# Attention result gathered from three half-empty groups of 128 rows into 192 dense rows ahead of its projection

**Profile.** One profiled execution on the slowest core, in us unless ns is written; L12 is line 12 of the kernel. 1 busy time (PEld: TensorE's weight loads), 2 busy tenths in 40 slices (PEclk: granted clock), 3 DMA queues, 4 the chain that ended last, 5 costly groups with the idle time before them and its releaser, 6 DMA issues. The chain is left out here.

```text
span 1948.9 us, 40486 instructions
## 1 busy us (share of the span) xinstructions
PE 1787.3 (92%) x11628; PEld 1221.9 (63%) x11628; DVE 1243.2 (64%) x3509; ACT 1012.0 (52%) x2406; POOL 290.8 (15%) x448
## 2 busy tenths in 40 slices
PE   5799999999999999999999987779999999999996
PEld 3566667667667667667667743446666666666664
DVE  3366776666767767777677665337776665665653
ACT  1255455455555555555545553346655566666662
POOL 5210120120210211111112011010110000110010
PEclk9899999999999999999999997789999999999998
DMA  4212221221221231221222223023344333343331
GB/s 163 63 43 54 67 69 50 61 77 42 67 83 34 62 84 35 70 78 44 62 78 58 56 77 91 24 70 94 91 105 105 86 98 98 88 113 97 96 89 28
DMA packets 161301, 143.59 MB, mean 74 GB/s; under 512 B 32284, under 2 KB 136488, under 8 KB 161064
## 3 DMA queue, kind: packets, MB, share of 16 engines
q1 hardware_dynamic: 157448, 136.69, 26.2%
q0 software_dynamic: 2304, 4.79, 1.0%
q10 hardware_dynamic: 1440, 0.75, 0.1%
HBM read 82.79 MB, written 50.16 MB: 68 GB/s over the span
## 5 line engine op out<-in xcount | busy, mean ns | idle before, releaser
L985 ACT ACTIVATE prob<-sps 128x324 f32<-128x324 f32 (+1 forms) x1392 | 562.0, 440 | 370.9 <-PE sps L1408 292.5
L1255 DVE TENSOR_REDUCE mxh<-mps 108x1 f32<-108x324 f32 x1152 | 515.2, 486 | 274.7 <-PE mps L1448 272.8
L1448 PE MATMUL mps<-kpack,qpack 96*108 96x324 bf16 x1728 | 386.3, 293 | 17.0 <-PEq L137 5.2
L1408 PE MATMUL sps<-qpack,kpack 128*128 128x324 bf16 (+1 forms) x1344 | 364.6, 311 | 19.0 <-DMA qpack<-mT 6.8
L1448 PEld LDWEIGHTS mps<-kpack,qpack 96*108 96x108 bf16 x1728 | 213.4, 130 | 137.4 <-issue 37.2
L1429 PE MATMUL aps<-prob,v 128*32 128x324 f32 x2688 | 261.9, 455 | 2.3 <-issue 0.7
L1408 PEld LDWEIGHTS sps<-qpack,kpack 128*128 128x128 bf16 (+1 forms) x1344 | 145.0, 112 | 128.1 <-ACT prob L985 70.7
L1387 PE MATMUL lin<-yT,w 128*128 128x324 f32 x576 | 184.0, 450 | 11.8 <-ACT g L884 9.8
L1255 DVE TENSOR_REDUCE mxs<-mps 108x2 f32<-108x392 f32 x288 | 160.5, 557 | 15.9 <-PE mps L1448 12.8
L797 POOL CAST piece<-rest 128x324 bf16<-128x324 f32 x96 | 43.5, 453 | 754.7 <-DVE rest L1086 744.1
L1387 PEld LDWEIGHTS lin<-yT,w 128*128 128x128 f32 x576 | 102.4, 192 | 58.3 <-issue 27.6
(11 more groups left out here) (158 smaller groups left out, 2401.5 us busy)
## 6 DMA issues: line engine op xcount, KB each, us to landing
qpack<-scr_q SPq DMA_DIRECT2D x96, 243.0 KB, 3.3
kpack<-scr_k SPq DMA_DIRECT2D x96, 121.5 KB, 3.4
scr_q<-piece SPq DMA_DIRECT2D x32, 243.0 KB, 2.8
scr_k<-piece SPq DMA_DIRECT2D x32, 243.0 KB, 3.5
kpack<-scr_k SPq DMA_DIRECT2D x96, 81.0 KB, 3.1
bc<-rec_d SPq DMA_DIRECT2D x112, 60.8 KB, 2.4
scr_q<-piece SPq DMA_DIRECT2D x32, 162.0 KB, 3.0
scr_q<-piece SPq DMA_DIRECT2D x64, 81.0 KB, 2.7
```

The source lines that it names most:

```text
L985: nc.scalar.activation(prob[0:rows, slot, :], sps[0:rows, n % 2, 0:N], ACT.Exp, scale=SCALE).then_inc(att.exped.sem, 1)
L1255: nc.vector.tensor_reduce(dst, src, AX.X, ALU.max, negate=True).then_inc(att.mps.free["dve"].sem, 1)
L1408: mm(sps[0:rows, n % 2, 0:N], kpack[:, 4 * q + hd, k * att.rows:k * att.rows + rows], qpack[:, 4 * q + hd, :], start=True, stop=True).then ...
L1448: done = mm(bank[0:P, s * SC:s * SC + k1 - k0], qpack[0:6 * D, 4 * q + hd, t * P:(t + 1) * P], kpack[0:6 * D, 4 * q + hd, k0:k1], start=Tr ...
```

**Starting point.**

| what | value |
|---|---|
| device time, median of 3 | 1955.93 us (1950.13 to 1956.04) |
| span of the profiled execution | 1948.9 us |
| TensorE (PE) busy | 1787.3 us, 92% |
| VectorE (DVE) busy | 1243.2 us, 64% |
| ScalarE (ACT) busy | 1012.0 us, 52% |
| PE busy, 150 to 1230 us (first layer) | 1013.14 of 1080 us |
| PE busy, 1330 to 1930 us (second layer) | 581.22 of 600 us |
| `norm` on DVE, first layer, 128 x 972 | 16 of 1171 ns |
| `norm` on DVE, second layer, 128 x 648 and 128 x 324 | 16 of 827 ns, 16 of 488 ns |
| DVE waiting at the first layer's `norm` for the spread reciprocals | 37.5 us in 16 waits |
| ACT waiting to write `av` until the second layer's `norm` is done | 31.9 us in 15 waits |

**Computes.**

```python
attn = jax.nn.softmax(jnp.einsum('bhqd,bhkd->bhqk', q, k) * scale, axis=-1)
out = jnp.einsum('bhqk,bhkd->bhqd', attn, v)
out = out.transpose(0, 2, 1, 3).reshape(B, N1, C)
out = out[:, :N, :]
return out @ W_proj + b_proj
...
x_attn = jnp.einsum('bhqk,bhkd->bhqd', attn, v)
y2 = jnp.concatenate([x_mlp, x_attn], axis=-1)
yg = jnp.einsum('becn,bnf->becf', dispatch, y2)
o = jnp.einsum('becf,of->beco', yg, w2) + b2
```

**Patch.** The 16 useful rows of each head are gathered by 12 transfers from `av` into `dense`: groups 0 and 1 fill the 128 rows of its first half, group 2 the first 64 rows of its second. SyncE issues them right after the denominators. The reciprocals are spread in the dense layout by 3 transfers instead of 4. `norm` is one instruction of 128 x 648 in either layer. The projection contracts over 128 and 65 rows; row 65 is a row of ones that carries the first layer's bias. ScalarE writes `av` again as soon as the denominators and the gather have been read from it.

```diff
 sp.dma_start(dsm[:, :], av[D:128:32, :, :]).then_inc(att.den_in.sem, 16)
+if att is one:
+    front.emptied(sp, i - 1, "proj4_1")
+else:
+    sp.wait_ge(att.normed.sem, att.normed.at(j - 1, 1))
...
+for q in range(GROUPS):
+    for hd in range(4):
+        p = HALFWAY * (q % 2) + D * hd
+        sp.dma_start(dense[p:p + D, q // 2, :], av[32 * hd:32 * hd + D, q, :]).then_inc(att.gathered.sem, 16)
...
-for hd in range(4):
-    n = 32 if hd == 0 and att is one else D
-    sp.dma_start(bc[32 * hd:32 * hd + n, :, :], rec_d[hd].partition_broadcast(n)).then_inc(att.bc_in.sem, 16)
+for q in range(GROUPS):
+    p = HALFWAY * (q % 2)
+    sp.dma_start(bc[p:p + HALFWAY, q // 2, :],
+                 rec_d.rearrange("h (q a n) -> h q a n", q=GROUPS, a=1)[:, q].broadcast_to([4, D, N])
+                 ).then_inc(att.bc_in.sem, 16)
...
-if q == 0 and att is one:
-    att.lin.emptied(act, i, "proj4_1")
-elif q == 0:
-    act.wait_ge(att.normed.sem, att.normed.at(i - 1, 1))
+if q == 0:
+    act.wait_ge(att.den_in.sem, att.den_in.at(j, 0))
+    act.wait_ge(att.gathered.sem, att.gathered.at(j, 0))
...
-dve.wait_ge(att.bc_in.sem, att.bc_in.at(j, 64))
-for x, q0, q1 in nav:
-    done = nc.vector.tensor_tensor(x, av[:, q0:q1, :], bc[:, q0:q1, :], ALU.mult)
-done.then_inc(att.normed.sem, 1)
+dve.wait_ge(att.gathered.sem, att.gathered.at(j, 16 * H))
+dve.wait_ge(att.bc_in.sem, att.bc_in.at(j, 16 * GROUPS))
+nc.vector.tensor_tensor(dst[:, :, :], dense[:, :, :], bc[:, :, :], ALU.mult).then_inc(att.normed.sem, 1)
...
+def attended(x, w):
+    return [x[:, 0, :], x[0:HALFWAY + 1, 1, :]], [w[:, 0, :], w[0:HALFWAY + 1, 1, :]]
...
-by_token(front, i, what, 2 * k + c, nav1,
-         [w_p1[:, q, :] for q in range(GROUPS)], P, last)
+by_token(front, i, what, 2 * k + c, *attended(dense, w_p1), P, last)
...
-by_token(moe, i, what, 2 * k + c, nav2,
-         [w_2a[:, q, :] for q in range(GROUPS)], P, last)
+by_token(moe, i, what, 2 * k + c, *attended(xT1, w_2a), P, last)
```

More of the change, by code:

```diff
@@ L29 @@
 GROUPS = 3
+HALFWAY = 64
 NP = 12
@@ L241, in __init__ @@
         self.rec_out = signal(name + "_rec_out", 16)
-        self.bc_in = signal(name + "_bc_in", 64)
+        self.gathered = signal(name + "_gathered", 16 * H)
+        self.bc_in = signal(name + "_bc_in", 16 * GROUPS)
         self.normed = signal(name + "_normed", 1)
@@ L298, in build @@
         w_qkv = sb("w_qkv", [KP, 2, 3 * C])
-        w_p1 = sb("w_p1", [128, GROUPS, C])
+        w_p1 = sb("w_p1", [128, 2, C])
         w_r = sb("w_r", [KC, 2, E])
@@ L304, in build @@
         w_2 = sb("w_2", [128, FT, C])
-        w_2a = sb("w_2a", [128, GROUPS, C])
+        w_2a = sb("w_2a", [128, 2, C])
         b_2 = sb("b_2", [P, 2, C])
@@ L314, in build @@
         drec = sb("drec", [P, 36])
-        bc = sb("bc", [128, GROUPS, N])
+        bc = sb("bc", [128, 2, N])
         pT = sb("pT", [128, 2, IMG])
@@ L357, in build @@
         av = sb("av", [128, GROUPS, N])
+        dense = sb("dense", [128, 2, N])
         ha = sb("ha", [P, T, C])
@@ L411, in build @@
         PICKED = (range(B // 2 + 1, B - 1), range(1, 6))
-        nav1 = [av[:, q, :] for q in range(GROUPS)]
-        nav2 = [xT1[:, 0, :], xT1[:, 1, :], xT2[:, 0, :]]
         acc2 = hc
@@ L552, in build @@
         gate_pe, gate_pool, gate_sp = signal("gate_pe", 0), signal("gate_pool", 0), signal("gate_sp", 0)
-        MEMSETS_POOL, SETUP_POOL, SETUP_DVE = 20, 24, 9
+        MEMSETS_POOL, SETUP_POOL, SETUP_DVE = 22, 26, 9
         block = ctx.enter_context(nc.Block())
@@ L566, in build @@
         w_2s = prob[:, 0:6, 0:C]
-        w_2as = prob[:, 6:9, 0:C]
+        w_2as = prob[:, 6:8, 0:C]
         def tiles2(bank):
@@ L640, in pack, with denominators @@
                                  ).then_inc(att.pack_in[q].sem, 16)
-            def denominators(att, name, k, j):
+            def denominators(att, name, k, j, i):
                 if name == "den":
@@ L649, in denominators @@
                     sp.dma_start(dsm[:, :], av[D:128:32, :, :]).then_inc(att.den_in.sem, 16)
+                    if att is one:
+                        front.emptied(sp, i - 1, "proj4_1")
+                    else:
+                        sp.wait_ge(att.normed.sem, att.normed.at(j - 1, 1))
+                        if comes_first(att, j):
+                            front.emptied(sp, B, "proj4_1")
+                    for q in range(GROUPS):
+                        for hd in range(4):
+                            p = HALFWAY * (q % 2) + D * hd
+                            sp.dma_start(dense[p:p + D, q // 2, :], av[32 * hd:32 * hd + D, q, :]).then_inc(att.gathered.sem, 16)
                 elif k == 0:
                     sp.wait_ge(att.inverted.sem, att.inverted.at(j, 1))
-                    sp.wait_ge(att.bc_in.sem, att.bc_in.at(j - 1, 64))
+                    sp.wait_ge(att.bc_in.sem, att.bc_in.at(j - 1, 16 * GROUPS))
                     if comes_first(att, j):
-                        sp.wait_ge(one.bc_in.sem, one.bc_in.at(B - 1, 64))
+                        sp.wait_ge(one.bc_in.sem, one.bc_in.at(B - 1, 16 * GROUPS))
                     sp.dma_start(rec_d.rearrange("h (c e) -> (h c) e", e=36), drec[:, :]).then_inc(att.rec_out.sem, 16)
@@ L670, in first_step @@
                 elif name in ("den", "spread"):
-                    denominators(one, name, k, j)
+                    denominators(one, name, k, j, i)
                 elif name == "pack":
@@ L726, in second_step @@
                 elif name in ("den", "spread"):
-                    denominators(two, name, k, j)
+                    denominators(two, name, k, j, i)
                 elif name == "pack":
@@ L757, in _ @@
                     *((v1s[32 * hd:32 * hd + LAST1, :, hd, D:D + 1], 1.0) for hd in range(4)), (kpack[0:KC, :, NK1:NK1P], 0.0),
-                    (kpack[6 * D:6 * D + 3, :, 0:NK1], 1.0), (yA[KC:KC + 1, :, :], 1.0), (bc[:, :, :], 1.0))
+                    (kpack[6 * D:6 * D + 3, :, 0:NK1], 1.0), (yA[KC:KC + 1, :, :], 1.0), (bc[HALFWAY:, 1, :], 1.0),
+                    (dense[HALFWAY:, 1, :], 0.0), (dense[HALFWAY:HALFWAY + 1, 1, :], 1.0))
             def memsets(sets, done):
@@ L992, in sums @@
                     act.wait_ge(att.summed.sem, att.summed.at(j, att.per * (q + 1)))
-                    if q == 0 and att is one:
-                        att.lin.emptied(act, i, "proj4_1")
-                    elif q == 0:
-                        act.wait_ge(att.normed.sem, att.normed.at(i - 1, 1))
+                    if q == 0:
+                        act.wait_ge(att.den_in.sem, att.den_in.at(j, 0))
+                        act.wait_ge(att.gathered.sem, att.gathered.at(j, 0))
                         if comes_first(att, j):
-                            front.emptied(act, B, "proj4_1")
+                            act.wait_ge(one.den_in.sem, one.den_in.at(B - 1, 16))
+                            act.wait_ge(one.gathered.sem, one.gathered.at(B - 1, 16 * H))
                     nc.scalar.copy(av[:, q, :], aps[:, 0:N]).then_inc(att.copied.sem, 1)
@@ L1095, in invert, with normalise @@
                 nc.vector.reciprocal(drec[:, :], dsm[:, :]).then_inc(att.inverted.sem, 1)
-            def normalise(att, j, nav):
-                dve.wait_ge(att.bc_in.sem, att.bc_in.at(j, 64))
-                for x, q0, q1 in nav:
-                    done = nc.vector.tensor_tensor(x, av[:, q0:q1, :], bc[:, q0:q1, :], ALU.mult)
-                done.then_inc(att.normed.sem, 1)
+            def normalise(att, j, dst):
+                dve.wait_ge(att.gathered.sem, att.gathered.at(j, 16 * H))
+                dve.wait_ge(att.bc_in.sem, att.bc_in.at(j, 16 * GROUPS))
+                nc.vector.tensor_tensor(dst[:, :, :], dense[:, :, :], bc[:, :, :], ALU.mult).then_inc(att.normed.sem, 1)
             turns = [0, 0]
@@ L1190, in first_step @@
                 elif name == "norm":
-                    normalise(one, j, [(av[:, :, :], 0, 3)])
+                    normalise(one, j, dense)
                 elif name == "proj4":
@@ L1291, in second_step @@
                     moe.filled(dve, i - 1, "fin_1")
-                    normalise(two, j, [(xT1[:, :, :], 0, 2), (xT2[:, 0:1, :], 2, 3)])
+                    normalise(two, j, xT1)
                 elif name == "recip":
@@ L1623, in padded, with by_halves @@
         return _np.pad(w, pad)
-    def by_heads(w):
-        w = _np.pad(w.reshape(GROUPS, 4, D, C), ((0, 0), (0, 0), (0, 32 - D), (0, 0)))
-        return w.reshape(GROUPS, 128, C).transpose(1, 0, 2)
+    def by_halves(w):
+        return _np.pad(w, ((0, 2 * 128 - C), (0, 0))).reshape(2, 128, C).transpose(1, 0, 2)
     def with_bias(w, b, p, k):
@@ L1664 @@
         "w_qkv": padded(rows(a["L1_attn_W_qkv"][:, heads], KC)),
-        "w_p1": with_bias(by_heads(a["L1_attn_W_proj"]), a["L1_attn_b_proj"], D, 0),
+        "w_p1": with_bias(by_halves(a["L1_attn_W_proj"]), a["L1_attn_b_proj"], HALFWAY, 1),
         "w_r": rows(a["L1_ffn_w_router"].T, KC),
@@ L1670 @@
```

(2 more changed lines are left out.)

**Effect.** Change in run time: +4.8%.

The changed kernel takes 2046.39 us (median of 4, 2042.03 to 2057.45) against 1953.03 us for the kernel before: a ratio of 1.0475, with a 95% interval of 1.0452 to 1.0499. The change makes it 93 us slower, far outside the range of 1917 to 1953 us.

What follows compares the result with a forecast made beforehand. The prediction took TensorE to bound both layers. Of at most 34 us from removed products it expected about 25 us to reach the end, allowed 3 to 5 us for delays, and forecast 1934 us, range 1917 to 1953.

Steps and rivals of the forecast that it cites:

- the cost of the twelve issues: On SyncE's queue: 12 more issues at 0.41 us each, the median of the spread's transfers, take 5 us.
- The allowance: Late spread in the first layer and late last-group keys in the second: 3 to 5 us in all for both.
- a few tenths of a microsecond for the reciprocals: First layer: 4.8 us lie between the denominators' issue and the reciprocals' store, so the spread is late by a few tenths.
- TensorE bounds both layers: TensorE busy 1013 of 1080 us in the first layer, 581 of 600 in the second; shortening its stream mostly shortens the time.
- the 1.06 us that the removed products were estimated at: Projection on TensorE: 6 fewer instructions at 0.177 us save 1.06 us per sequence and layer, 34 us at most in all.
- The gain: Shorter projection on TensorE: 34 us at most, of which three quarters, about 25 us, were expected to reach the end.
- ScalarE's 31.9 us of waiting: ScalarE's waiting for the second layer's normalisation, 31.9 us, goes, which may give TensorE a few us.
- The strongest way to the other side: Both layers: gathers issue at 0.6 us, TensorE waits about 2.5 us a sequence, about 2000 us; chance of slower 0.10.

**Why the prediction was wrong.**

- **The step that failed: the cost of the twelve issues.** The prediction put them at 0.41 us each, the median of the transfers that spread the reciprocals, 5 us in all, and allowed 3 to 5 us over the whole kernel for the keys and reciprocals that come late by them. They took 0.63 us each, 7.56 us in all. The main cause of the loss is this time in SyncE's queue: in the second layer the last group's keys were issued 8.9 us after the denominators in place of 1.6 us, and the next sequence's keys and the reciprocals were late as well. Over some 13 passes of that layer TensorE's matmuls waited 40.6 us for keys in place of 1.3 us. After such a wait TensorE ran in part at the lower clock (1.2 GHz in place of 2.4): six product instructions took 1.96 us instead of 1.14 us, with a granted clock of 0.74 to 0.83. Issuing the second layer's twelve transfers from GpSimd, with everything else as changed, took the time from 2046.39 to 1967.72 us. Adding the twelve to the kernel before, for nobody's use, took it from 1951.70 to 2032.89 us.
- **The allowance was too small even at 0.41 us.** The prediction's own figures have the last group's keys land near 1541 us, some 3 us after their issue ends near 1538 us, and TensorE read them at 1540.06 us. By these figures that is about 1 us in each of 16 passes of the second layer, or 16 us, and not 3 to 5 us in all.
- **Which layer.** With the second layer's twelve issues cut to three of 64 rows, the kernel took 1968.88 us, 77.5 us less than changed; with the first layer's cut as well, 1952.19 us, another 16.7 us less. In both layers the prediction had the delay small. In the first it was to be a few tenths of a microsecond for the reciprocals: their store went from 5.4 to 8.6 us after the denominators, VectorE's waits for the spread went from 37.5 to 116.4 us (58.5 us with three gathers and the same spread), and TensorE stood idle 18.6 us for the normalised rows.
- **A step that wasn't seen: the shape of the spread.** The prediction had no term for spreading the reciprocals by three transfers in place of four. With three gathers a pass in both kernels, the three-transfer spread took 1952.19 us and the four-transfer spread 1931.66 us, 20.5 us less (about 18 us when each is taken against the kernel before in its own series). The three land later: the first layer's normalisation starts 6.45 us after the store of the reciprocals, and 4.98 us with the four, at a DMA share of 0.26 at most against 0.61. It doesn't all fall in the first layer: in the profiled runs about 8 us lie between the first layer's first and last issue of the denominators, 6 us in the change to the second layer and 6 us in the second layer.
- **What bounds the kernel.** It was said that TensorE bounds both layers and that a shorter stream of products shortens the time. That held where little was delayed: with three gathers a pass and the four-transfer spread, a first-layer pass fell from 71.0 to 70.1 us (mean of the fourteen between the first and the fifteenth issue of the denominators), and the kernel took 1931.66 us against 1950.03 us. In the second layer a steady pass fell only from 40.7 to 40.2 us, about half of the 1.06 us that the removed products were estimated at; why only half isn't shown.
- **The gain.** About 25 us of 34 were expected to reach the end; 18.4 us did in that kernel. This term was somewhat large, and it isn't the error. ScalarE's 31.9 us of waiting did go, as said; what that gave TensorE no run shows by itself.
- **The strongest way to the other side** was named in kind: gathers that issue as slowly as the denominators, 0.6 us each. It was priced at about 2000 us; it left out the slow clock behind each wait, the second wait for keys later in the pass, and the spread. Giving a slower kernel a chance of only 0.10 was the misjudgement: the transfers nearest in kind, from SBUF to SBUF, were the denominators at 0.64 us.

The loss of the second layer divides as follows. Between its first and its last issue of the denominators the changed kernel takes 676 us, and 612 us with three gathers in place of twelve in that layer alone. For the same matmuls TensorE is busy 611.1 us against 584.7 us, at a granted clock of 0.95 against 0.99, and idle 64.9 us against 27.3 us: of these 64 us some 26 are slower products and some 38 are waiting. The rest of the 77.5 us lies outside this stretch. Moving the gathers behind the last group's keys gave back only 27 us, as the other waits grew.

The differences of 77.5, 16.7 and 20.5 us were taken one after the other, so that they add up to the whole way from 2046.39 to 1931.66 us is no proof of them; in another order each could differ. The kernels with three gathers leave the heads' rows unseparated and project other values than the reference, so their times are prices and no replacement. With the right rows gathered, the fastest was the one with GpSimd's issues, 1967.72 us, and the kernel before took 1947.57 us beside it: no such kernel here was faster than the kernel before.

**What to carry to other kernels.**

Price a new transfer by two things: how long its issue holds the queue, taken from a row with the same source, target and shape, and what stands behind it in that queue. Twelve small ones sent an urgent one out 7.3 us later and made a pass of the second layer 3.7 us longer (44.4 us in place of 40.7); from another engine's queue they cost no more than three. When a transfer is reshaped, look at the DMA share while it runs: three transfers led by a dimension of four stayed near a quarter of the engines, at 0.26. And when the engine that bounds the kernel gets a new wait, add the slow products that follow it.

**What the runs showed of the hardware.**

- A gather of 16 rows from SBUF to SBUF (20.2 KB) took a median of 0.589 us to issue on SyncE, and three of 64 rows (81.0 KB) took 1.79 us, 0.60 us each: four times the rows hardly changed it.
- GpSimd issued the same gathers in a median of 0.484 us. In two of sixteen passes it paused after the eighth, 3.97 and 0.9 us; in the others it did not.
